# One fp32 product in place of three fp16 products for experts and router, bias products side by side, fewer filler products, in an eight-core transformer kernel

**Trace summary.** The page is one execution under the profiler, slowest core; times in us unless marked ns, Lnnn a source line. Parts: engine busy times, 40 slices in busy tenths (PEclk is TensorE's granted clock), DMA queues, the critical chain, the costliest instruction groups (busy, mean ns, idle before and its releaser), DMA issues.

```text
span 78.3 us, 1678 instructions; the slowest of 8 cores (76.4 to 78.3 us)
## 1 busy us (share of the span) xinstructions
PE 70.8 (90%) x568; PEld 43.3 (55%) x568; DVE 51.7 (66%) x159; ACT 47.2 (60%) x113; POOL 34.0 (43%) x60
## 2 busy tenths in 40 slices
PE   5995777999999999999999999998989799999950
PEld 2354544759457948234436697665677365434730
DVE  1042586661928854824957998888857959999970
ACT  4211335965978988895879999658789545210000
POOL 0020356000000899596020065999999987700000
PEclk9999999758999999999999999999999999999999
DMA  0989999539999500000000000000000000000022
GB/s 7 238 194 300 295 322 322 156 119 336 355 331 339 205 17 0 4 0 0 0 0 0 0 0 8 0 0 4 0 0 8 0 0 0 0 0 4 0 72 70
DMA packets 2765, 7.26 MB, mean 93 GB/s; under 512 B 826, under 2 KB 1602, under 8 KB 2116
## 3 DMA queue, kind: packets, MB, share of 16 engines
q1 hardware_dynamic: 2612, 7.05, 29.2%
q10 hardware_dynamic: 144, 0.09, 0.4%
HBM read 6.88 MB, written 0.26 MB: 91 GB/s over the span
## 4 chain that ended last, share of the span: by engine, by line
PE 71%; DVE 10%; DMA 7%; ACT 4%; issue 3%; SPq 1%; DVEq 0%; ACTq 0%
PE bank L627 12%; PE bank L482 8%; DMA wq_sb<-wq 7%; PE bank L441 6%; PE bank L517 5%; PE bank L606 5%; PE bank L549 4%; PE bank L620 4%; PE bank L487 3%; PE bank L411 3%; PE bank L472 3%; PE bank L556 2%; PE bank L563 2%; PE bank L541 2%; PE bank L456 2%
## 5 line engine op out<-in xcount | busy, mean ns | idle before, releaser
L627 PE MATMUL bank<-warm 128*64 128x512 bf16 x46 | 14.3, 439 | 0.9 <-DVE plus_half L1078 0.9
L1539 POOL TENSOR_SCALAR w_r<-w,w_inv 128x512 f32<-128x512 f32 x8 | 5.4, 693 | 12.0 <-DVE w_inv L1129 12.0
L1531 POOL TENSOR_TENSOR ew_low<-ew,ew_high 128x512 f16<-128x512 f32 x8 | 9.2, 1156 | 0.1
L627 PEld LDWEIGHTS bank<-warm 128*64 128x64 bf16 x46 | 4.9, 123 | 7.4 <-issue 4.7
L1089 DVE TENSOR_TENSOR a0t_probsT<-bank,a0t_probsT 128x512 f16<-128x512 f32 (+1 forms) x12 | 6.7, 597 | 1.9 <-ACT a0t_probsT L779 1.9
L1525 POOL TENSOR_SCALAR ew<-ew 128x512 f32<-128x512 f32 x8 | 4.9, 617 | 5.1 <-ACT ew_high L779 4.6
L482 PE MATMUL bank<-first,a0t_probs 128*128 128x128 f32 x40 | 6.5, 295 | 0.7 <-ACT a0t_probs L799 0.5
L1316 DVE SCALAR_TENSOR_TENSOR e_acc<-bank,e_mix_w,e_acc 128x256 f32<-128x256 f32 x14 | 6.3, 478 | 0.5
L779 ACT ACTIVATE a0t_probsT<-bank 128x512 f16<-128x512 f32 (+1 forms) x12 | 6.2, 523 | 0.6 <-PE bank L482 0.2
L832 ACT ACTIVATE w_t<-w_r,minus_magic 128x512 bf16<-128x512 f32 x8 | 5.5, 723 | 0.7 <-POOL w_r L1539 0.7
L482 PEld LDWEIGHTS bank<-first,a0t_probs 128*128 128x128 f32 x40 | 4.7, 150 | 1.8 <-issue 1.7
(11 more groups left out here) (193 smaller groups left out, 162.5 us busy)
## 6 DMA issues: line engine op xcount, KB each, us to landing
w<-w SPq DMA_DIRECT2D x2, 1024.0 KB, 10.4
ew<-experts SPq DMA_DIRECT2D x2, 1024.0 KB, 16.8
layer_sb<-layer SPq DMA_DIRECT2D x1, 1024.0 KB, 15.7
first<-pack_a SPq DMA_DIRECT2D x1, 333.0 KB, 4.3
x_in<-x SPq DMA_DIRECT2D x2, 128.0 KB, 4.3
wq_sb<-wq SPq DMA_DIRECT2D x1, 256.0 KB, 5.8
wv_sb<-wv SPq DMA_DIRECT2D x1, 256.0 KB, 5.5
wo_sb<-wo SPq DMA_DIRECT2D x1, 256.0 KB, 6.2
```

What stands on the lines that cost most here:

```text
L627: pe.matmul(bank[0:64, :], warm[:, :], warm[:, :].unsqueeze(1).to_broadcast([P, HALF // 64, 64]), start=True, stop=True)
L1531: G.tensor_tensor(ew_low[:, c, 2 * g:2 * g + 2, :].rearrange("p e n -> p (e n)"), ew[:, c, 2 * g:2 * g + 2, :].rearrange("p e n -> p (e n) ...
L1539: G.tensor_scalar(piece(w12_r, n, i), piece(w12, n, i), w_inv[:, n:n + 1], MAGIC, ALU.mult, ALU.add).then_inc(s_round[n], 1)
```

**Old kernel.**

| what | value |
|---|---|
| median of 3 runs | 80.45 us (79.91 to 80.86) |
| profiled execution, its own time | 80.13 us |
| its span, slowest core (core 5) | 78.3 us (cores 76.4 to 78.3) |
| granted TensorE clock, core 5 | 0.978 |
| TensorE busy | 70.8 us, 90% |
| VectorE, ScalarE, GpSimd busy | 51.7, 47.2, 34.0 us |
| chain that ended last, by engine | TensorE 71%, VectorE 10%, DMA 7%, ScalarE 4% |
| filler products | 46, 14.3 us busy |

**Reference program.**

```python
x = x + tanh(g_xattn[0]) * xattn0(layernorm(x), ctx, Wq, Wk, Wv, Wo)   # 16 heads of 16, softmax over 77 keys
x = x + tanh(g_ffn[0])   * ffn0(layernorm(x), w1, b1, w2, b2)
x = x + tanh(g_xattn[1]) * xattn1(layernorm(x), ctx, W_q, W_kv, W_proj)
x = x + tanh(g_ffn[1])   * ffn1(layernorm(x), router_w, router_b, expert_w, expert_b)

def bitlinear(x, w, b):            # ffn0: bitlinear(gelu(bitlinear(x, w1, b1)), w2, b2), w1 is (1024, 256)
    xq = act_quant(rmsnorm(x))     # rounded to 127 steps of the row's absolute maximum
    wq = weight_quant(w)           # -1, 0 or 1, times mean(abs(w))
    return einsum('bsd,fd->bsf', xq, wq) + b

def ffn1(x, router_w, router_b, expert_w, expert_b):
    probs = softmax(einsum('bsd,ed->bse', x, router_w) + router_b)
    weights, top1 = max(probs), argmax(probs)
    y_all = einsum('bsd,eod->bseo', x, expert_w) + expert_b      # 8 experts, each 256 x 256
    return take_along_axis(y_all, top1) * weights
```

**Patch.**

- Experts and router: the fp16 parts go; each product is one fp32 matmul of the fp32 weights and input per 128 rows of the contraction. The calls that made the parts go from ScalarE, GpSimd and VectorE.
- The two bias products of a tile in layer 0's feed-forward (one row of the array each, at different rows) are issued one behind the other.
- 12 filler products are left of 46. `abs_sum` has 2 columns per weight in place of 4, so absolute sums, rounding and ternary weights are made in 2 pieces of 1,024 columns per weight.
- The sum of squares plus epsilon comes from one ScalarE square over 257 columns, the added one a constant, in place of VectorE statistics and a GpSimd step.
- The lists of all engines are reordered.

```diff
--- before
+++ after
...
-WSCALE = 1024.0
+GUARD_SCALE = ((1.0 + EPS) / D) ** 0.5
+GUARD = EPS / GUARD_SCALE
+EXPERT_SCALE = D ** -0.5
+EXPERT_GUARD = (EPS * D) ** 0.5
...
-        abs_sum = sb("abs_sum", [P, 2, 4])
+        abs_sum = sb("abs_sum", [P, 2, 2])
...
-        rw_parts = sb("rw_parts", [P, 2, C, E], F16)
+        rw_minus = sb("rw_minus", [P, C, E])
...
-        ew_high = sb("ew_high", [P, C, E, D], F16)
-        ew_low = sb("ew_low", [P, C, E, D], F16)
...
-            def hidden_bias(f, half):
+            def hidden_bias(f):
 
                 pe.wait_ge(f.s_xqT, 2)
                 pe.wait_ge(s_small, SMALL)
-                row = slice(half * STRIPE, half * STRIPE + 1)
-                pe.matmul(f.banks[1 + half][:, :], f.over_row[row, :], b1_rows[row, :], start=False, stop=True,
-                          tile_position=(half * STRIPE, 0)).then_inc(f.s_h_psum, 1)
+                for half in range(2):
+                    row = slice(half * STRIPE, half * STRIPE + 1)
+                    pe.matmul(f.banks[1 + half][:, :], f.over_row[row, :], b1_rows[row, :], start=False, stop=True,
+                              tile_position=(half * STRIPE, 0)).then_inc(f.s_h_psum, 1)
...
             def router(e):
-                pe.wait_ge(A1[e.t].s_x_out, 2)
-                pe.wait_ge(e.s_high, 1)
-                pe.wait_ge(s_small_low, 1)
-                pe.wait_ge(e.s_low, 1)
-                for n, (xs, half) in enumerate(((e.xT_high, 0), (e.xT_high, 1), (e.xT_low, 0))):
-                    for c in range(C):
-                        mm = pe.matmul(e.banks[1][:, 0:E], xs[:, c, :], rw_parts[:, half, c, :],
-                                       start=(n == 0 and c == 0), stop=(n == 2 and c == C - 1))
+                pe.wait_ge(e.s_xT, 1)
+                pe.wait_ge(s_small_high, 1)
+                for c in range(C):
+                    mm = pe.matmul(e.banks[1][:, 0:E], e.xT[:, c, :], rw_minus[:, c, :], start=(c == 0), stop=(c == C - 1))
                 mm.then_inc(e.s_route_psum, 1)
...
-            def expert_pair(e, g, n):
-
-                xs, ws = ((e.xT_high, ew_high), (e.xT_high, ew_low), (e.xT_low, ew_high))[n]
-                if n == 0:
-                    pe.wait_ge(e.s_high, 1)
-                    pe.wait_ge(s_ew_high, C * (g + 1))
-                    if g == 2:
-                        pe.wait_ge(e.s_low, 1)
-                if n == 1:
-                    pe.wait_ge(s_ew_low, C * (g + 1))
-                if n == 2:
-                    pe.wait_ge(e.s_low, 1)
+            def expert_pair(e, g):
+
+                pe.wait_ge(s_ew0, 16)
+                pe.wait_ge(s_ew1, 16)
+                pe.wait_ge(e.s_xT, 1)
                 for c in range(C):
-                    mm = pe.matmul(e.pair_bank(g)[:, :], xs[:, c, :], ws[:, c, 2 * g:2 * g + 2, :].rearrange("p e o -> p (e o)"),
-                                   start=(n == 0 and c == 0), stop=(n == 2 and c == C - 1))
-                if n == 2:
-                    mm.then_inc(e.s_pair, 1)
+                    mm = pe.matmul(e.pair_bank(g)[:, :], e.xT[:, c, :], ew[:, c, 2 * g:2 * g + 2, :].rearrange("p e o -> p (e o)"),
+                                   start=(c == 0), stop=(c == C - 1))
+                mm.then_inc(e.s_pair, 1)
 
             def last_expert(e, n):
 
-                pe.wait_ge(s_ew_high, C * E // 2)
-                pe.wait_ge(s_ew_low, C * E // 2)
-                pe.wait_ge(e.s_low, 1)
                 pe.wait_ge(EX[0].s_acc, ((2, 4), (6, 8))[e.t][n % 2])
+                pe.wait_ge(e.s_xT, 1)
                 dst = e.expert_psum(n)
-                for xs, ws in ((e.xT_high, ew_high), (e.xT_high, ew_low), (e.xT_low, ew_high)):
-                    for c in range(C):
-                        mm = pe.matmul(dst, xs[:, c, :], ws[:, c, n, :], start=(ws is ew_high and xs is e.xT_high and c == 0),
-                                       stop=(xs is e.xT_low and c == C - 1))
+                for c in range(C):
+                    mm = pe.matmul(dst, e.xT[:, c, :], ew[:, c, n, :], start=(c == 0), stop=(c == C - 1))
                 mm.then_inc(e.s_pair, 1)
 
...
-            keep_warm(11, banks[1][1])
+            keep_warm(4, banks[1][1])
             query_turn(A0[0])
             keys(0, [banks[1][2 + o][:, 0:KEYS] for o in range(C)])
             query(A0[0])
             scores(A0[0])
+            query_turn(A0[1])
             values(0, banks[1][3])
-            query_turn(A0[1])
+            keep_warm(2, banks[1][1])
             max_turn(A0[0])
             subtract_max(A0[0], 0)
             subtract_max(A0[0], 1)
             value_rows(0, 0, banks[1][2])
+            keep_warm(2, banks[1][1])
             value_rows(0, 1, banks[1][3])
             probs_turn(A0[0], 0)
             probs_turn(A0[0], 1)
             probs_turn(A0[0], 2)
-            keep_warm(1, banks[1][1])
-            keep_warm(1, banks[1][1])
             query(A0[1])
+            scores(A0[1])
             weigh_high(A0[0], 0)
             weigh_high(A0[0], 1)
             weigh_low(A0[0], 0)
             weigh_high(A0[0], 2)
             weigh_low(A0[0], 1)
             weigh_low(A0[0], 2)
-            scores(A0[1])
+            keep_warm(1, banks[0][1])
+            weight_sum(0, banks[0][2][:, D:D + PIECES])
+            max_turn(A0[1])
             heads_turn(A0[0])
-            keep_warm(5, banks[0][1])
-            max_turn(A0[1])
-            attn_out(A0[0])
             subtract_max(A0[1], 0)
             subtract_max(A0[1], 1)
-            weight_sum(0, banks[0][2][:, D:D + PIECES])
-            keep_warm(1, banks[0][0])
-            weight_sum(1, banks[0][3][:, D:D + PIECES])
+            attn_out(A0[0])
             probs_turn(A0[1], 0)
             probs_turn(A0[1], 1)
+            weigh_high(A0[1], 0)
             probs_turn(A0[1], 2)
+            weigh_high(A0[1], 1)
+            weight_sum(1, banks[0][3][:, D:D + PIECES])
             ff_turn(FF[0])
-            keys(1, [banks[0][3][:, o * KEYS:(o + 1) * KEYS] for o in range(C)])
-            weigh_high(A0[1], 0)
-            weigh_high(A0[1], 1)
             weigh_low(A0[1], 0)
             weigh_high(A0[1], 2)
+            pe.wait_ge(A0[1].s_probsT_low, 2)
+            keep_warm(1, banks[1][1])
             weigh_low(A0[1], 1)
             weigh_low(A0[1], 2)
-            keep_warm(2, banks[1][1])
+            keys(1, [banks[0][3][:, o * KEYS:(o + 1) * KEYS] for o in range(C)])
+            heads_turn(A0[1])
             over_turn(FF[0])
-            keep_warm(2, banks[1][1])
-            heads_turn(A0[1])
-            query_means(banks[1][3][:, D:2 * D])
-            attn_out(A0[1])
             hidden(FF[0], 1)
             hidden(FF[0], 0)
-            hidden_bias(FF[0], 0)
-            keep_warm(5, banks[1][0])
+            attn_out(A0[1])
+            hidden_bias(FF[0])
+            keep_warm(1, banks[1][0])
+            query_means(banks[1][3][:, D:2 * D])
+            keep_warm(1, banks[1][0])
             ff_turn(FF[1])
-            keep_warm(2, banks[1][1])
-            hidden_bias(FF[0], 1)
-            values(1, banks[1][3][:, 0:D])
             over_turn(FF[1])
             hidden(FF[1], 1)
             hidden(FF[1], 0)
-            hidden_bias(FF[1], 0)
-            hidden_bias(FF[1], 1)
-            keep_warm(9, banks[0][1])
+            hidden_bias(FF[1])
             hidden_turn(FF[0], 0)
             hidden_turn(FF[0], 1)
-            pe.wait_ge(FF[1].s_gel, 1)
-            keep_warm(4, banks[1][1])
+            values(1, banks[1][3][:, 0:D])
             ff_out(FF[0], 0)
             ff_out(FF[0], 1)
-            hidden_turn(FF[1], 0)
-            hidden_turn(FF[1], 1)
-            query_turn(A1[0])
             value_rows(1, 0, banks[0][3])
             value_rows(1, 1, banks[1][3])
+            hidden_turn(FF[1], 0)
+            query_turn(A1[0])
+            hidden_turn(FF[1], 1)
             ff_out(FF[1], 0)
             query(A1[0])
             ff_out(FF[1], 1)
             scores(A1[0])
             query_turn(A1[1])
-            keep_warm(2, banks[1][1])
             query(A1[1])
             max_turn(A1[0])
-            keep_warm(1, banks[1][0])
             subtract_max(A1[0], 0)
             subtract_max(A1[0], 1)
             scores(A1[1])
...
             max_turn(A1[1])
             weigh_high(A1[0], 0)
             weigh_high(A1[0], 1)
+            weigh_low(A1[0], 0)
             subtract_max(A1[1], 0)
             subtract_max(A1[1], 1)
-            weigh_low(A1[0], 0)
             weigh_high(A1[0], 2)
             weigh_low(A1[0], 1)
             weigh_low(A1[0], 2)
             probs_turn(A1[1], 0)
+            heads_turn(A1[0])
             probs_turn(A1[1], 1)
-            heads_turn(A1[0])
             probs_turn(A1[1], 2)
+            attn_out(A1[0])
             weigh_high(A1[1], 0)
             weigh_high(A1[1], 1)
             weigh_low(A1[1], 0)
-            attn_out(A1[0])
+            expert_turn(EX[0])
```

(219 more changed lines are left out.)

163 lines of the change are left out of this document (64 added, 99 removed).

**After the run.** Run time went up by 1.8%.

| what | before | after |
|---|---|---|
| median time | 80.38 us (4 runs, 79.91 to 80.86) | 81.71 us (4 runs, 81.42 to 85.06) |
| ratio after to before | | 1.018, 95% interval 1.012 to 1.024 |
| profiled execution, its own time | 80.13 us | 85.06 us |
| its spans, all cores | 76.4 to 78.3 us | 75.9 to 83.3 us |
| TensorE, ScalarE, GpSimd busy, slowest core | 70.8, 47.2, 34.0 us | 71.1, 42.2, 18.5 us |

The change made the kernel slower by 1.8%.

What follows compares the result with a forecast made beforehand. The prediction took TensorE to set the time almost everywhere, with 71% of the chain of waits. Its sum was 80.4 + 1.5 - 3 - 1.5 - 0.5 + 1 = 77.9 us, range 75.0 to 81.0 us.

Steps and rivals of the forecast that it cites:

- The clock costs 1 us: Whole kernel: with 12 fillers in place of 46 TensorE idles more, part may run at the lower level; +1 us.
- The strongest way to slower: First attention and feed-forward: granted clock halves over some 6 us, experts cost full 2.9 us; near 82 us; slower 0.15.
- The end costs 2.9 us more in products: Experts at the end: fp32 products add 2.9 us, the new order gives some back; counted as +1.5 us.
- the relief of ScalarE and VectorE: ScalarE loses 4.7 us of high parts, mostly in attention 1, VectorE statistics and low parts; -0.5 us.
- The feed-forward part gives 3 us: Feed-forward part: filler runs and the costly second bias product go, up to 4.3 us; counted as -3 us.
- Attention 0 gives 1.5 us: Attention 0: seven more fillers removed and earlier scores of the second tile; about -1.5 us.

**Why the prediction was wrong.**

The prediction was 77.9 us, from 75.0 to 81.0, with 0.74 on faster. The kernel takes 81.71 us.

**Main cause: the start.** The changed kernel has 4 fillers ahead of its first transpose instead of 11, and the tile that they read is written behind an input statistic that waits for a DMA, so they start at 3.7 to 4.3 us and not at 0.94 us. On five of eight cores TensorE then enters the first query product at the 1.2 GHz level: 1.85 to 2.08 us where the kernel before takes 1.10 to 1.16 us on all cores. The time is that of the slowest core. With only these two lines put back the kernel took 78.73 us, 2.2% under the kernel before, and all cores ran that product in 1.10 to 1.16 us. With only these two changed in the kernel before, that one rose from 80.16 to 83.72 us (ratio 1.036). The loss goes and comes with the start, in both kernels.

Of the two lines, the number of fillers sets the pace. Eleven fillers gave full pace on all eight cores, with the operand written early (78.73 us) or late (80.56 us, as the first query product then starts at 9.0 to 10.3 and not at 6.8 to 7.7 us). Four fillers gave full pace on three cores with the operand late (81.71 us) and on none with it early (84.12 us).

The Trainium skill, "TensorE: Matmul & The Clock Gate", section "What's actually happening", says that the throttled state is the default and that activity releases it. The trace agrees: four early fillers, with gaps of 1.76 and 0.68 us behind them on core 0, left all eight cores at half pace (2.00 to 2.08 us), and eleven fillers lifted all eight (1.10 us), even when they started late.

Step by step:

- *The clock costs 1 us, because TensorE stands idle more with 12 fillers.* This is the main step that failed. The mechanism was named, but it was sized as idle time spread over the kernel, from no row, and without looking at the start. The start alone measured 3.0 us (81.71 against 78.73 us). Behind the start, the long runs of fillers could go at no cost: on core 5 the feed-forward part got faster, at full pace. Nor did the clock fall more often there. One fall, as on core 5 before (granted clock 0.50 from 16 to 18 us), leaves a mean of about 0.98 over a core's span. That mark stands on 4 of 32 cores in four executions with the start put back (the fifth took 87.07 us), and on 14 of 56 cores in seven executions of the kernel before on the same chip. The rows to look at were the first ones of TensorE: eleven fillers keep it busy for 3.9 to 4.9 us ahead of the first transpose, four for 1.9 us.
- *The strongest way to slower is that the fillers held the clock, with about 82 us.* That is nearly what happened, in kind and in size: half pace in the first attention on five cores, and an end that cost 3.1 us more. Only the feed-forward part had no share in it. The chance given to slower was 0.15. The cut from eleven to four fillers, which decides it, stands in the diff as the first line of TensorE's list.
- *The end costs 2.9 us more in products and 1.4 us come back, net 1.5 us, and the relief of ScalarE and VectorE gives another 0.5 us.* This step failed too. The price of the products was a little small: six pairs at 1.72 against 1.30 us and four singles at 0.87 against 0.66 us are 3.4 us. What came back was overrated. From the last row maximum of attention 1 to the first expert pair it is 8.44 us after and 8.74 us before on core 5, 0.3 us less; TensorE's expert stretch is without a wait of note in both kernels, so every microsecond of product counts. Net +3.1 us where the forecast had +1.0.
- *The feed-forward part gives 3 us.* Right: 3.4 us on core 5, from the second tile's attention output to its feed-forward output. The two bias products take 1.06 us together, and the runs of five and nine fillers are gone.
- *Attention 0 gives 1.5 us by seven fewer fillers and earlier scores.* About 1 us came, and not from the seven fillers: with all eleven back ahead of the first transpose, the second tile's row maximum starts at 17.1 to 18.0 us, against 18.3 to 18.9 us before on the six cores whose clock had not fallen; with four it starts at 17.9 to 18.6 us on the three cores at full pace. From there to the attention output it was 11.48 against 11.31 us, though eight fillers fewer stand in that stretch. One pair of products moved in ahead of that output (hidden products, 1.04 us) and another of the same length moved out behind it (1.03 us), so the fillers there seem to have stood in waits; no run took this apart.

From the second tile's row maximum on, the changed kernel is as long as the kernel before, 55.80 against 55.93 us: -3.4 us in the feed-forward part, +3.1 us at the end. So the forecast's gain rested on an end that was priced 2 us too low. Without its 1 us for the clock the forecast is 76.9 us, and with the start put back the kernel took 78.73 us, 1.8 us more; what gain remained there against the kernel before, 1.4 us, was lost twice over by the slow start, 3.0 us.

What stays open is why the slow cores stay slow for so different times. Core 1 is at full pace by 10.4 us and core 3 only by 24.3 us, with the same list of work. No run took this apart.

With the start put back, and every expert product made as three fp16 products on one constant tile (the experts' weights left out), the kernel took 76.99 us instead of 78.73 us, only 1.7 us of the 3.4 us less; VectorE then ended its sums 1.6 us behind TensorE. So a cheaper product alone would not have undone the price at the end, in this order of work.

**What to carry to other kernels.**

Fillers are of two kinds, and they are judged apart: those under the first DMA wait carry the clock into the first product and are free there, while those in the middle stand in waits or on the path. Before cutting or moving the first ones, look at how far they reach and at what starts them. Their operand should depend on nothing that is loaded, so that they run under the DMA wait, and they must be enough. To reach up to the first transpose without a gap was not enough here: four late fillers did, and five of eight cores were at half pace. An early operand does not make up for the number either: four fillers took 84.12 us with it and 81.71 us with a late one. On several cores the slowest counts, so read the first products on every core, not the mean.

**What the runs showed of the hardware.**

- The column of the granted clock reads 1.00 on stretches where every product takes twice its time. On core 3 after, from 8 to 12 us (the table by windows; behind the length of the stretch, 4.00, the columns are busy us of TensorE, its weight load, VectorE, ScalarE and GpSimd, then the granted clock, the DMA share and GB/s):

```profile
8.00:12.00 4.00, 3.02 (x22) 2.73 (x24) 1.26 (x5) 0.38 (x1) 0.00 (x0) 1.00 1.00 315
```

  The first query product there takes 2.08 us against 1.10 us on core 5. A fall behind a stretch at full pace does show: 0.50 on core 5 before, from 16 to 18 us. The pace at the start is therefore read from the length of one product, the same one on all cores. The Trainium skill, "TensorE: Matmul & The Clock Gate", section "Seeing it yourself", warns against full trust in the single clock events of a trace; here that warning applies.
- The same list of work, started within 0.6 us on all cores, gave both paces, three cores at 1.10 to 1.13 us and five at 1.85 to 2.08 us. Which cores fall behind changes from one execution of the same kernel to the next: in its six executions the slowest core was core 3, 1, 5, 1, 5 and 4, and core 3, with a span of 83.3 us in the profiled one, took 76.1 to 79.5 us in the others. So with four fillers and a late start the pace is not set by the list alone, and with eight cores the slowest of eight counts each time.
